# Third and last cross attention: keys split in two halves, values placed between, parts made by three engines

## The chip, the core and the metric

The kernel runs on one core of a Trainium2 chip as one launch. The core has TensorE (matmuls, into PSUM), VectorE, ScalarE, GpSimd and SyncE (SP), each with its own in-order stream of instructions; they wait for each other on semaphores. DMAs are issued by SP here, and a few by ScalarE, and run on 16 shared DMA engines. PSUM has eight banks of 512 float32 columns; SBUF holds everything else. The metric is the device time of the launch in microseconds.

## The reference

A perceiver: 256 queries of width 256 (x) run through four layers of cross attention against a fixed context of 4096 rows, self attention and a feed-forward part. The two cross attentions that matter here have 16 heads of width 16:

```python
q = (queries @ Wq + bq) -> 16 heads        # 256 x 16 each
k = (context @ Wk + bk) -> 16 heads        # 4096 x 16 each
v = (context @ Wv + bv) -> 16 heads
# layer 2: softmax over all 4096 scores of a query
out = softmax(q @ k.T * SCALE) @ v @ Wo + bo
# layer 3: only the 32 largest scores of each query and head count
topk_scores, idx = top_k(q @ k.T / SCALE, 32)
out = (softmax(topk_scores) @ v[idx]) @ Wo.T + bo
```

## The kernel before

Each cross attention is a call of `cross` (layers count from 0: the third is layer 2, the last layer 3; both take `biased_heads`). The context lies transposed in SBUF (`ctxT`) throughout. Scores are wanted to float32 precision from bf16 matmuls, so queries and keys are cut into three bf16 parts, which go to DRAM and come back stacked: six slots of 16 rows, 96 partitions by 4096 keys for one head (`stack_keys`, three DMAs of 384, 256 and 128 KB; `stack_queries`, six DMAs). The head's maxima later sit in three more partitions of the queries' stack (96 to 98), against rows of ones in the keys' stack, so one matmul gives scores with the maximum taken off.

**Split part** (`split_columns`, L1405 to L1467). 18 items: two of queries (256 wide), sixteen of keys (two halves of heads by eight cuts of 512 keys). TensorE projects an item into one of banks 0 to 3 (L1477). ScalarE copies it twice with the bias, in float32 and in bf16 (L1440, L1441); VectorE subtracts, casts and subtracts again (L1456 to L1458) for the other two parts; SP stores three parts (L1465), with a ring of five. Between items stand value projections (`Values.make`, L1507, and the copy `Values.keep`, L1514): 16 of 32 in layer 2, 26 in layer 3. The block ends when the last store has landed (L1467).

**Layer 2, `exponentials`.** SP loads ten stacks at once, ScalarE issues the query loads, GpSimd fills the ones with a memset (L1577), six more values are made, then the first maxima: 64 score tiles of the first four heads, three banks at a time (L1589), VectorE taking one maximum over three banks (L1700), a value every second step or so. Then the main loop: exponentials on ScalarE, maxima of the next four heads on VectorE.

**Layer 3, `largest`.** A block of scores is one head and 128 queries: eight cuts of 512 keys, in three PSUM banks (L2238). VectorE takes the largest eight of 128 columns at a time (MAX8, L2423), 32 per block, and nine more instructions (L2436, L2438) find the 32 largest of a block while the next one is scanned. TensorE goes by half blocks (`at`); `LAG` = 7 half blocks behind the scores comes the second pass. GpSimd makes a head's thresholds (L2384 to L2390), TensorE turns them (`turn`, L2246), ScalarE puts them into the queries' stack (`place`, L2350), TensorE shifts scores by them (`shift`, L2252), ScalarE eases (L2333, L2337), TensorE pushes (L2277), ScalarE takes exponentials (L2346). VectorE's first instruction is the negation of an identity (L2447). Each engine's order is written out by hand in these functions.

## Time and profile before

| | us |
|---|---|
| median of 3 runs (2247.55 to 2257.39) | 2254.6 |
| profiled execution, its own time | 2254.4 |
| its span, first to last instruction | 2252.6 |
| TensorE busy | 1726.4 |
| VectorE busy | 1331.6 |
| ScalarE busy | 967.0 |
| GpSimd busy | 389.1 |
| third cross attention, split part to first maxima's end | 1127.7 to 1236.5 |
| last cross attention, split part | 1577.0 to 1637.0 |

Matmuls overlap, so TensorE's busy time says little about how near it is to its peak; where an engine's idle time lies, and what ended it, says more. In the names, `I-11445ks` is the stack of keys in layer 2, `I-15887ks` that of layer 3, `I-11020part` and `I-15408part` are the parts.

### The profile page before, as it was taken

What the parts mean: (1) busy time and instruction counts of PE and PEld (TensorE: products, weight loads), DVE (VectorE), ACT (ScalarE), POOL (GpSimd) and SP (SyncE); (2) the same over time, 40 slices, a digit from 0 to 9 for tenths busy, and PEclk for the clock granted to TensorE, in tenths of its full rate; (3) what the DMA queues carried; (4) which work ended last, traced back from release to release, by engine and by line L of the source; (5) the groups of instructions that cost most, each with busy time, mean ns of one, the idle gap of its engine ahead of it and who ended that gap; (6) DMA issues with size and microseconds to landing.
All of it is one profiled execution on the core that took longest, in us unless ns stands there. A gap on an engine that the chain in (4) does not pass through costs nothing. (4 is left out here: it accounts for less than half of the span.)

```text
span 2252.6 us, 31446 instructions
## 1 busy us (share of the span) xinstructions
PE 1726.4 (77%) x11498; PEld 1072.0 (48%) x11528; DVE 1331.6 (59%) x3315; ACT 967.0 (43%) x1499; POOL 389.1 (17%) x245
## 2 busy tenths in 40 slices
PE   4648998947469995479986999357958898856499
PEld 3434554536335554368853555224624444434288
DVE  3948882558578843232256884152589999947400
ACT  1423666414416672011141667121517887834132
POOL 2661000003440000000005000000026556510000
PEclk9869999778789995589988999679969999977599
DMA  4164310001472201324149120512341122000332
GB/s 126 50 144 80 57 29 13 7 22 29 127 132 45 42 1 48 123 75 160 62 133 152 33 54 1 215 34 90 116 78 37 36 44 43 15 3 1 113 112 80
DMA packets 97451, 155.50 MB, mean 69 GB/s; under 512 B 19573, under 2 KB 80840, under 8 KB 90763
## 3 DMA queue, kind: packets, MB, share of 16 engines
q1 hardware_dynamic: 96523, 150.28, 26.2%
q10 hardware_dynamic: 768, 3.15, 0.9%
q8 instruction: 94, 1.54, 0.3%
q14 instruction: 66, 0.54, 0.1%
HBM read 126.39 MB, written 27.00 MB: 68 GB/s over the span
## 5 line engine op out<-in xcount | busy, mean ns | idle before, releaser
L1507 PE MATMUL psum<-area,ctxT 128*128 128x256 f32 x512 | 146.7, 426 | 41.6 <-PEq L97 40.8
L2252 PE MATMUL psum<-I-15882qs,I-15887ks 99*128 99x256 bf16 x872 | 133.8, 276 | 32.2 <-ACT I-15900pT L2346 27.0
L2346 ACT ACTIVATE I-15900pT<-psum 128x1024 f32<-128x1024 f32 x128 | 127.4, 1023 | 58.5 <-PE psum L2277 53.8
L1685 ACT ACTIVATE I-6101pT<-psum 128x1024 f32<-128x1024 f32 x128 | 124.1, 1021 | 58.3 <-PE psum L1627 58.0
L1685 ACT ACTIVATE I-1118pT<-psum 128x1024 f32<-128x1024 f32 x128 | 124.1, 1021 | 57.4 <-PE psum L1627 57.0
L1685 ACT ACTIVATE I-11446pT<-psum 128x1024 f32<-128x1024 f32 x128 | 124.1, 1021 | 55.3 <-PE psum L1627 55.0
L1507 PEld LDWEIGHTS psum<-area,ctxT 128*128 128x128 f32 x512 | 109.4, 217 | 77.9 <-issue 58.0
L1710 DVE TENSOR_REDUCE I-6102pm<-psum 128x1 f32<-128x512 f32 x192 | 119.7, 683 | 17.3 <-PE psum L1604 17.3
L1710 DVE TENSOR_REDUCE I-1119pm<-psum 128x1 f32<-128x512 f32 x192 | 119.7, 683 | 16.0 <-PE psum L1604 15.9
L1710 DVE TENSOR_REDUCE I-11447pm<-psum 128x1 f32<-128x512 f32 x192 | 119.6, 683 | 14.5 <-PE psum L1604 14.4
L2252 PEld LDWEIGHTS psum<-I-15882qs,I-15887ks 99*128 99x128 bf16 x872 | 76.0, 98 | 100.0 <-ACT I-15900pT L2346 55.6
L2423 DVE MAX8 ctxT<-psum 128x8 f32<-128x128 f32 x512 | 112.4, 276 | 6.2 <-PE psum L2238 6.2
L2423 DVE MAX8 I-15888cand<-psum 128x8 f32<-128x128 f32 x512 | 113.6, 279 | 3.7 <-PE psum L2238 3.7
L2238 PE MATMUL psum<-I-15887ks,I-15882qs 96*128 96x512 bf16 x256 | 99.5, 409 | 20.6 <-DVE ctxT L2423 11.2
L2397 POOL TENSOR_SCALAR I-15899y<-I-15899y 128x1024 f32<-128x1024 f32 x30 | 83.2, 2772 | 111.6 <-ACT I-15899y L2333 111.6
L2337 ACT ACTIVATE I-15898r<-psum 128x1024 bf16<-128x1024 f32 x90 | 89.4, 1036 | 3.2 <-PE psum L2252 3.2
L1519 POOL MEMSET I-11017vp<- 128x512 f32 (+1 forms) x2 | 1.4, 770 | 482.7 <-POOLq L97 482.7
L1884 PE MATMUL psum<-area,ctxT 128*128 128x256 f32 x256 | 66.8, 415 | 13.4 <-ACT I-5297rows L1933 11.6
L2399 POOL TENSOR_TENSOR I-15900pT<-I-15900pT,I-15899y 128x1024 f32<-128x1024 f32 x30 | 71.0, 2368 | 6.7 <-ACT I-15900pT L2346 6.4
L1627 PE MATMUL psum<-I-6099qs,I-6100ks 99*128 99x256 bf16 x512 | 70.4, 279 | 0.4
L830 DVE TENSOR_TENSOR I-10147h<-I-10148a,psum 128x256 f32<-128x256 f32 x56 | 23.6, 421 | 79.3 <-ACT I-10148a L806 79.3
L806 ACT ACTIVATE I-10148a<-psum 128x256 f32<-128x256 f32 x56 | 21.5, 384 | 113.3 <-PE psum L771 113.3
(656 smaller groups left out, 3737.6 us busy)
## 6 DMA issues: line engine op xcount, KB each, us to landing
I-14438up_w<-in_L_ffn_w SPq DMA_DIRECT2D x8, 1024.0 KB, 11.0
I-14439down_w<-in_L_ffn_w SPq DMA_DIRECT2D x8, 1024.0 KB, 11.2
I-28568up_w<-in_L_ffn_w SPq DMA_DIRECT2D x8, 1024.0 KB, 5.1
I-28569down_w<-in_L_ffn_w SPq DMA_DIRECT2D x8, 1024.0 KB, 7.7
I-9909up_w<-in_L_ffn_w1T SPq DMA_DIRECT2D x8, 896.0 KB, 4.7
I-9910gated_w<-in_L_ffn_w3T SPq DMA_DIRECT2D x8, 896.0 KB, 7.4
I-9911down_w<-in_L_ffn_w2T SPq DMA_DIRECT2D x8, 896.0 KB, 9.4
key_parts<-I-256part SPq DMA_DIRECT2D x48, 128.0 KB
```

The lines of the kernel that those rows point to most:

```text
L1507: last = nc.tensor.matmul(bank[:, 0:D], self.core.ctxT[:, k, i * P:(i + 1) * P], self.w[:, k, :], start=k == 0, stop=k == DT - 1)
L1627: last = nc.tensor.matmul(core.bank[2 * (i % 2) + h // 2][:, (h % 2) * T:(h % 2 + 1) * T], ks[:, head % RING, k * P:(k + 1) * P], qs[:, he ...
L1685: nc.scalar.activation(pT[:, i % HELD, :].rearrange("p (a b) -> p a b", b=BANK), core.psum[:, 2 * (i % 2):2 * (i % 2) + 2, :], ACT.Exp, sc ...
L1710: nc.vector.tensor_reduce(pm[:, h * TT + t, c:c + 1], core.bank[4 + i % 3], AX.X, ALU.max).then_inc(*top.step())
L1884: last = nc.tensor.matmul(core.bank[i % 3][:, 0:D], src[:, k, at:at + P], weight[:, k, :], start=k == 0, stop=k == DT - 1)
L2238: nc.tensor.matmul(ring(place_of(i)), qs[0:STACK, h, t * P:(t + 1) * P], ks[0:STACK, h % KEYS, c * BANK:(c + 1) * BANK], start=True, stop= ...
L2252: last = nc.tensor.matmul(pair(j)[:, k // 2, (k % 2) * T:(k % 2 + 1) * T], ks[:, h % KEYS, (4 * i + k) * P:(4 * i + k + 1) * P], qs[:, h, ...
L2337: nc.scalar.activation(halves(r[:, j % 2, :]), pair(j), ACT.Relu, scale=-STEEP).then_inc(*eased.step())
L2346: nc.scalar.activation(halves(pT[:, j % HELD, :]), pair(j), ACT.Exp, scale=scale).then_inc(*weighed.step())
L2397: chain(nc.gpsimd.tensor_scalar(above, above, 0.0, None, ALU.is_ge))
L2399: nc.gpsimd.tensor_tensor(pT[:, j % HELD, :], pT[:, j % HELD, :], above, ALU.mult).then_inc(*picked.step())
L2423: last = nc.vector.max(cand(n)[:, 8 * j:8 * j + 8], sets[:, a, :, :])
```

## The change

Both cross attentions with `biased_heads` get a new split part, `split_first`, with ten items: the two of queries and the eight of the first half of heads. 24 of 32 values follow behind all ten. The parts of an item are made by three engines: ScalarE the high one, VectorE the difference (one instruction out of PSUM), ScalarE the middle one, GpSimd the last. The ring has four places and lies in the space of `pT`. SP issues the query loads behind the fourth item and three stacks behind the last store. The block ends without waiting for these loads.

The other eight key items stand in the next block: in layer 2 one in every second step of the first maxima, in layer 3 one or two at the end of each of the first six half blocks of scores; the last eight values stand there too. VectorE, ScalarE, GpSimd and SP get their share in their own orders. ScalarE waits for the last store before it writes to `pT`. In all four cross attentions the ones come by a DMA from a row in DRAM, which a new DMA fills in the second block of the program, in place of GpSimd's memset.

```diff
+class Split:
+    RING = 4
...
+    def project(self, pe, i, bank, behind):
+        emit, _, j, _, _ = self.items[i]
+        if behind is not None:
+            self.reached(pe, self.taken, behind + 1)
+        emit(j, self.core.bank[bank]).then_inc(*self.made.step())
+    def high(self, act, i, bank):
...
+        self.reached(act, self.made, i + 1)
+        if i >= self.RING:
+            self.reached(act, self.stored[r], 16 * PARTS * (i // self.RING))
+        self.core.nc.scalar.activation(self.part[:, 0, r, 0:width], self.core.bank[bank][:, 0:width], ACT.Identity,
+                                       bias=bias).then_inc(*self.whole.step())
+    def low(self, dve, i, bank):
...
+        self.reached(dve, self.whole, i + 1)
+        if i >= 2:
+            self.reached(dve, self.rest, i - 1)
+        self.core.nc.vector.scalar_tensor_tensor(out=self.left[:, i % 2, 0:width], in0=self.core.bank[bank][:, 0:width], scalar=bias,
+                                                 in1=self.part[:, 0, i % self.RING, 0:width], op0=ALU.add,
+                                                 op1=ALU.subtract).then_inc(*self.taken.step())
+    def mid(self, act, i):
...
+        self.core.nc.scalar.copy(self.part[:, 1, i % self.RING, 0:width], self.left[:, i % 2, 0:width]).then_inc(*self.middle.step())
+    def last(self, pool, i):
...
+        self.core.nc.gpsimd.tensor_tensor(part[:, 2, :], self.left[:, i % 2, 0:width], part[:, 1, :],
+                                          ALU.subtract).then_inc(*self.rest.step())
...
+EARLY = 24
+def split_first(core, split, n, queries, values, stacks, qs):
...
+            for i in range(n):
+                split.project(pe, i, bank=i % 4, behind=i - 4 if i >= 4 else None)
+            for v in range(EARLY):
+                values.make(pe, v, banks=(4, 5))
...
+            for i in range(n):
+                split.high(act, i, bank=i % 4)
+                if i >= 1:
+                    split.mid(act, i - 1)
+            split.mid(act, n - 1)
+            for v in range(EARLY):
+                values.keep(act, v, banks=(4, 5))
...
+            for i in range(n):
+                split.store(sp, i)
+                if i == queries + 1:
+                    split.all_stored(sp, queries - 1)
+                    stacks.load_queries(sp, qs, core.query_parts)
+            split.all_stored(sp, n - 1)
+            for h in range(3):
+                stacks.load(sp)
@@ exponentials, TensorE @@
                 for j in range(len(firsts)):
                     first_scores(j)
+                    for i in beside(j):
+                        split.project(pe, i, key_bank, behind=i - 1 if i > later[0] else None)
                     for v in values_beside(j):
@@ exponentials, VectorE @@
                     for j, cut in enumerate(firsts):
+                        for i in beside(j - 1):
+                            split.low(dve, i, key_bank)
@@ largest, TensorE, end of a half block @@
+                        for i in keys_beside(at):
+                            split.project(pe, i, i % 2, behind=i - 2 if i - 2 >= later[0] else None)
+                        for v in values_beside(at):
+                            values.make(pe, v, banks=(2, 3))
@@ largest, ScalarE @@
+                    for at in range(BESIDE):
+                        for i in keys_beside(at):
+                            split.high(act, i, i % 2)
+                        for v in values_beside(at):
+                            values.keep(act, v, banks=(2, 3))
+                        for i in keys_beside(at - 1):
+                            split.mid(act, i)
                     place(0)
+                    for i in keys_beside(BESIDE - 1):
+                        split.mid(act, i)
+                    split.all_stored(act, later[-1])
@@ largest, GpSimd @@
-                    nc.gpsimd.memset(ks[STACK:STACK + ROWS_M, :, :], 1.0).then_inc(*ones_in.step())
-                    pool.wait_ge(*ones_in.reached(1))
+                    for at in range(BESIDE - 1):
+                        for i in keys_beside(at):
+                            split.last(pool, i)
                     thresholds(0)
+                    for i in keys_beside(BESIDE - 1):
+                        split.last(pool, i)
@@ perceiver, second block @@
+                nc.vector.memset(core.ones16[:], 1.0).then_inc(*core.counter("ones_made").step())
...
+                sp.dma_start(core.one_rows.rearrange("(p c) -> p c", p=P),
+                             core.ones16[:]).then_inc(*core.counter("ones_out").step(16))
```

`BESIDE` is 6, and `keys_beside(at)` gives 1, 1, 2, 1, 1, 2 items for half blocks 0 to 5.

What stands on TensorE at the end of layer 2's split part and in its first maxima, before (L1477 key item, L1507 value, L1589 first scores; two matmuls are an item or a value, the profile counts them as four):

```order
898 L1477 MATMUL psum<-ctxT,area 128x512 x2
899 L1507 MATMUL psum<-area,ctxT 128x256 x2
900 L1477 MATMUL psum<-ctxT,area 128x512 x2
901 L1507 MATMUL psum<-area,ctxT 128x256 x2
902 L1477 MATMUL psum<-ctxT,area 128x512 x2
903 L1507 MATMUL psum<-area,ctxT 128x256 x2
904 L97 UNCONDITIONAL_BRANCH
905 L1579 UNCONDITIONAL_BRANCH
906 L1507 MATMUL psum<-area,ctxT 128x256 x12
907 L1589 MATMUL psum<-I-11445ks,I-11444qs 128x512 x9
908 L1507 MATMUL psum<-area,ctxT 128x256 x2
```

and now (L1572 query or key item, L1602 value, L1693 first scores):

```order
871 L1524 UNCONDITIONAL_BRANCH
872 L1572 MATMUL psum<-xnT,area 128x256 x4
873 L1572 MATMUL psum<-ctxT,area 128x512 x16
874 L1602 MATMUL psum<-area,ctxT 128x256 x48
875 L98 UNCONDITIONAL_BRANCH
876 L1683 UNCONDITIONAL_BRANCH
877 L1693 MATMUL psum<-I-11027ks,I-11026qs 128x512 x9
878 L1572 MATMUL psum<-ctxT,area 128x512 x2
879 L1602 MATMUL psum<-area,ctxT 128x256 x2
880 L1693 MATMUL psum<-I-11027ks,I-11026qs 128x512 x6
881 L1572 MATMUL psum<-ctxT,area 128x512 x2
882 L1693 MATMUL psum<-I-11027ks,I-11026qs 128x512 x3
```

The values stand together behind ten items, and every second step of the first maxima holds a key item.

On TensorE at the start of layer 3's scores, before (L2238 scores, L2246 turn, L2252 shift):

```order
1267 L97 UNCONDITIONAL_BRANCH
1268 L2220 UNCONDITIONAL_BRANCH
1269 L1507 MATMUL psum<-area,ctxT 128x256 x12
1270 L2238 MATMUL psum<-I-15887ks,I-15882qs 128x512 x25
1271 L2246 MATMUL psum<-ident,I-15896m 3x128 x2
1272 L2238 MATMUL psum<-I-15887ks,I-15882qs 128x512 x3
1273 L2252 MATMUL psum<-I-15882qs,I-15887ks 128x256 x4
1274 L2238 MATMUL psum<-I-15887ks,I-15882qs 128x512
```

and now, from the third half block to the sixth (L2378 scores, L1572 key items, L1602 values):

```order
1221 L1572 MATMUL psum<-ctxT,area 128x512 x4
1222 L1602 MATMUL psum<-area,ctxT 128x256 x4
1223 L2378 MATMUL psum<-I-15408ks,I-15407qs 128x512 x4
1224 L1572 MATMUL psum<-ctxT,area 128x512 x2
1225 L1602 MATMUL psum<-area,ctxT 128x256 x2
1226 L2378 MATMUL psum<-I-15408ks,I-15407qs 128x512 x4
1227 L1572 MATMUL psum<-ctxT,area 128x512 x2
1228 L1602 MATMUL psum<-area,ctxT 128x256 x2
1229 L2378 MATMUL psum<-I-15408ks,I-15407qs 128x512 x4
1230 L1572 MATMUL psum<-ctxT,area 128x512 x4
1231 L1602 MATMUL psum<-area,ctxT 128x256 x4
1232 L2378 MATMUL psum<-I-15408ks,I-15407qs 128x512
```

Where scores stood alone, key items and values stand between half blocks.

On GpSimd at the start of layer 3's scores, before (a memset, then the first head's thresholds):

```order
74 L2373 UNCONDITIONAL_BRANCH
75 L2402 MEMSET I-15887ks 3x16384
76 L2384 TENSOR_TENSOR I-15893gap<-I-15890top 128x2
77 L2385 ISA
78 L2385 TENSOR_SCALAR I-15893gap<-I-15893gap 128x2
```

and now:

```order
74 L2524 UNCONDITIONAL_BRANCH
75 L1499 TENSOR_TENSOR I-15409pT<-I-15409pT 128x512 x6
76 L2535 TENSOR_TENSOR I-15748gap<-I-15745top 128x2
77 L2536 ISA
78 L2536 TENSOR_SCALAR I-15748gap<-I-15748gap 128x2
79 L2537 TENSOR_TENSOR I-15749low<-I-15748gap,I-15745top 128x2
80 L2538 CAST I-15751m<-I-15749low 128x2
81 L2539 TENSOR_TENSOR I-15750rest<-I-15749low,I-15751m 128x2
82 L2540 CAST I-15751m<-I-15750rest 128x2
83 L2541 TENSOR_TENSOR I-15751m<-I-15750rest,I-15751m 128x2
84 L1499 TENSOR_TENSOR I-15409pT<-I-15409pT 128x512 x2
```

Six last parts stand ahead of the first thresholds in place of the memset, and two behind them.

## Rows read from the trace of the kernel before

Rows of busy time read: stretch, its length, then for TensorE matmuls, weight loads, VectorE, ScalarE, GpSimd the busy us and instructions, then granted TensorE clock (1.00 is 2.4 GHz, 0.50 is 1.2 GHz), DMA engines' mean busy share, GB/s. Timeline rows: start us, us, engine, line, operation, out<-in, count, and in brackets the idle time before and what ended it. Waits: who waited for whom, us in total, times, longest. Groups: busy us, mean ns of one, idle us before them.

**Rows 1.** Busy time by stage, the third and the last cross attention, core 0

```profile
1127.00:1181.00 54.00, 46.01 (x137) 27.73 (x136) 31.22 (x55) 26.66 (x53) 1.39 (x2) 0.91 0.42 131
1181.00:1198.00 17.00, 7.06 (x24) 5.63 (x24) 0.00 (x0) 2.24 (x6) 16.88 (x1) 0.70 0.96 148
1198.00:1236.00 38.00, 28.37 (x104) 13.24 (x104) 35.32 (x22) 3.84 (x11) 17.35 (x1) 0.91 0.94 162
1577.00:1637.00 60.00, 53.55 (x177) 34.62 (x177) 31.27 (x55) 29.88 (x62) 1.43 (x3) 0.96 0.37 114
1654.00:1690.00 36.00, 23.97 (x66) 7.01 (x68) 35.35 (x170) 6.84 (x8) 1.40 (x7) 0.55 0.22 38
1700.00:1800.00 100.00, 90.29 (x756) 45.86 (x759) 97.68 (x458) 80.36 (x92) 59.23 (x56) 1.00 0.20 41
```

**Rows 2.** Timeline, third cross attention, split part (start, us, engine, line)

```profile
1127.72 3.75 PE L1477 MATMUL psum<-xnT,area 128*128 128x256 f32 x8 [0.70 <-PEq L97]
...
1145.37 0.69 ACT L1440 ACTIVATE I-11018full<-psum,area 128x512 f32<-128x512 f32 x1 [1.05 <-PE psum L1477]
...
1145.96 0.68 ACT L1441 ACTIVATE I-11020part<-psum,area 128x512 bf16<-128x512 f32 x1
1146.03 1.88 PE L1477 MATMUL psum<-ctxT,area 128*128 128x512 f32 x4
...
1147.75 1.03 PE L1507 MATMUL psum<-area,ctxT 128*128 128x256 f32 x4
```

**Rows 3.** Timeline, third cross attention, from the hand-over to the first maxima's end

```profile
1181.16 7.06 PE L1507 MATMUL psum<-area,ctxT 128*128 128x256 f32 x24 [7.45 <-PEq L97]
...
1198.59 2.74 PE L1589 MATMUL psum<-I-11445ks,I-11444qs 96*128 96x512 bf16 x6 [10.37 <-DMA I-11444qs<-query_parts]
...
1205.77 30.64 DVE L1700 TENSOR_REDUCE I-11447pm<-psum 128x3 f32<-128x1536 f32 x19 [0.59 <-PE psum L1589]
...
1236.45 0.22 DVE L1703 TENSOR_REDUCE I-11448m<-I-11447pm 128x8 f32<-128x64 f32 x1
```

**Rows 4.** Waits of the DMA queue's own engine, SP, 1120 to 1260

```profile
SPq L1467 <- DMA key_parts<-I-11020part: 2.7, 1, 2.7
```

**Rows 5.** Busy time in two short stretches of the third cross attention

```profile
1184.00:1186.00 2.00, 2.00 (x10) 1.69 (x9) 0.00 (x0) 0.98 (x3) 2.00 (x1) 0.88 0.89 115
1205.00:1210.00 5.00, 3.82 (x18) 1.87 (x17) 4.41 (x4) 0.75 (x2) 5.00 (x1) 1.00 1.01 179
```

**Rows 6.** Timeline, last cross attention, from the split part's end to the first thresholds

```profile
1632.11 1.80 SPq L1465 DMA_DIRECT2D key_parts<-I-15408part  x3
...
1636.95 13.75 POOL L2402 MEMSET I-15887ks<- 3x16384 bf16 x1 [58.57 <-POOLq L97]
...
1637.00 13.76 DVE L2447 TENSOR_SCALAR I-15897minus<-ident 128x128 bf16<-128x128 bf16 x1 [4.92 <-PEq L97]
1654.01 2.20 PE L2238 MATMUL psum<-I-15887ks,I-15882qs 96*128 96x512 bf16 x4 [9.18 <-DMA I-15882qs<-query_parts]
...
1654.65 6.82 DVE L2423 MAX8 ctxT<-psum 128x8 f32<-128x128 f32 x34 [3.90 <-PE psum L2238]
...
1677.52 0.20 POOL L2384 TENSOR_TENSOR I-15893gap<-I-15890top 128x2 f32<-128x2 f32 x1 [26.82 <-DVE I-15890top L2436]
...
1679.19 0.20 POOL L2390 TENSOR_TENSOR I-15896m<-I-15895rest,I-15896m 128x2 bf16<-128x2 f32 x1
```

**Rows 7.** Groups of instructions by form, GpSimd and VectorE, whole program

```profile
L1982 POOL TENSOR_TENSOR I-5309part<-I-5308full,I-5309part 128x512 bf16<-128x512 f32 x8 | 13.4, 1681 | 13.0 <-ACT I-5309part L1945 13.0
...
L819 DVE SCALAR_TENSOR_TENSOR x<-psum,I-28567gate,x 128x256 f32<-128x256 f32 x16 | 7.7, 484 | 105.5 <-PE psum L783 105.5
...
L2444 DVE SCALAR_TENSOR_TENSOR I-15900pT<-psum,I-15900pT 128x1024 f32<-128x1024 f32 x8 | 9.4, 1219 | 9.9 <-ACT I-15900pT L2346 9.9
```

**Rows 8.** Timeline, first cross attention, GpSimd

```profile
130.53 1.16 POOL L1982 TENSOR_TENSOR I-256part<-I-255full,I-256part 128x512 bf16<-128x512 f32 x1 [1.88 <-ACT I-256part L1945]
```

**Rows 9.** DMA issues, third cross attention, first DMA of a stack

```profile
I-11445ks<-key_parts SPq DMA_DIRECT2D x16, 384.0 KB, 15.7
```

315 lines of the change are left out of this document (188 added, 127 removed).

## Prediction

> **What bounds the kernel now.** I read the table by stages first [rows 1]. Only the third and the last cross attention are touched in earnest, and each begins with a part that splits queries and keys (54 and 60 us), then a gap of 17 us in which TensorE works for 7 us and the DMA engines are busy at 0.96, then the scores. Next the timeline of the split part [rows 2]: a key item costs TensorE 1.72 us (1147.75 less 1146.03) and a value item 0.86 us, back to back; ScalarE and VectorE wait for it. So TensorE bounds the split part: 2 queries, 16 keys and 16 values (26 in the last). Then the hand-over [rows 3]: block entered at 1181.1, first score at 1198.6, the queries' and the first stack's way through DRAM and back. From there VectorE bounds: one maximum over three banks per 1.66 us ((30.64 - 0.69) / 18), done at 1236.45. In the last attention it is the same up to the first score at 1654.0 [rows 6], and after it VectorE is at 97.7 of 100 us [rows 1]: a block of 32 MAX8 and its nine finds is 45 instructions, so 9.6 us (97.7 / 458 x 45), and whatever stops VectorE there is paid in full. All times below are against the profiled execution, 2254.4 us (span 2252.6), which lies on the median of the runs, 2254.6.
>
> **The split part, both attentions.** T is its first matmul (1127.7 and 1577.0). Removed from it: 8 key items, 13.8 us of TensorE. Values: 24 now, behind the ten items and not between them. An item's chain is made, high part on ScalarE (0.68, at a pace of 0.59, [rows 2]), difference on VectorE, middle part on ScalarE (as wide, so taken the same), last part on GpSimd, three DMAs on SP (1.80, [rows 6]). The difference is a form the trace lacks in this size; a scalar_tensor_tensor out of PSUM takes 0.484 at 256 columns and 1.219 at 1024 [rows 7], so 0.73 at 512, at a pace of 0.67. GpSimd's subtraction of this very form takes 1.16 alone [rows 8] and 1.68 on average beside a VectorE with two inputs in SBUF [rows 7]; I take 1.2, since VectorE's other input is now in PSUM, and keep 1.7. A store's landing: SP waited 2.7 us for the last one [rows 4]; I take 2.5.
> The start is at half clock as before (3.75 us for two query items [rows 2]); the last key is made at T + 18.3. But the ring of parts has four places: item i + 4 waits until item i has landed, and ScalarE does high(i + 1) ahead of mid(i). Round that ring: 3c = 0.59 + 0.59 + 1.2 + 1.8 + 2.5 + 0.2, so c = 2.3 us an item, against 1.8 for SP's issue and 1.72 for TensorE. Behind item 3, SP also issues six query loads, 2.7 us. Walking the ten items through, with both, high(0) to high(9) start at T + 2.1, 3.8, 6.4, 8.1, 9.8, 12.4, 14.9, 16.7, 21.3 and 23.1 (from the fifth on each at the landing of the one four before; SP issues queries from 14.2 to 16.9 and the fifth item behind them), ScalarE is through with mid(9) at T + 25.5 and the last store lands at T + 31.8. TensorE has made two values by T + 20 and waits for ScalarE; from T + 25.5 the other 22 take 22 x 0.86 = 18.9 us. It has idled 5.5 us, so I add 2.2 for a cold start: at 1181.1, after 7.5 us idle, the granted clock was half and rose inside 1184 to 1186 [rows 5]. Then one copy (0.4) and the change of block (0.7): T + 47.7. Queries are long in, and the three stacks are issued from T + 31.8 on; 1.2 MB of queries and first stack took at most 17.5 us before under ten stacks' load [rows 3], and 384 + 256 + 128 KB need 4.8 us at the 162 GB/s of [rows 1], so the first is in by T + 41. Hence first scores at 1175.4 instead of 1198.6 (**23.2 us** early) and at 1624.7 instead of 1654.0 (**29.3 us**, since 26 values and not 16 went there before).
>
> **Third attention, first maxima.** Added: VectorE eight differences, 8 x 0.67 = 5.4 us, all on the path. TensorE: in every second step one key item. From the release by a maximum, three scores, key and value make 0.64 + 1.72 + 0.86 and the next three scores 0.64, 3.9 us; VectorE needs 2 x 1.66 + 0.67 = 4.0. It just hides; I add 0.4. The cold start of the scores goes (37.9 us from the first score to 1236.45, against 0.75 + 21 x 1.66 + 0.69 = 36.4): 1.5 back. Stores and stack loads share SP's queue and the DMA engines, which carry 162 GB/s here [rows 1]; eight stores and five stacks are 7.1 MB, 44 us at that rate in a stretch of 42, but the stack they end with is needed only afterwards, and ScalarE's wait for the last store falls about where its first exponential does. GpSimd's memset of 34 us goes; nobody waited for it. Sum: 23.2 - 5.4 - 0.4 + 1.5 = **18.9 us** won.
>
> **Last attention, first six half blocks.** Here the key items (1, 1, 2, 1, 1, 2) and as many values stand between one half block of scores and the next. A cut is four MAX8 of 0.20 (34 in 6.82, [rows 6]), 0.8 us, with two finds of 0.35 1.5. VectorE has at most three cuts in store: 2.4 us without finds, 4.5 with. One key and one value cost 2.6 + 0.4 for the next score. Walking through, in us from the first score: TensorE is done with the extra work of the six at 4.1, 8.1, 15.6, 21.2, 25.9 and 34.8; VectorE has emptied the ring at 3.5, 8.3, 15.2, 20.9, not at all, and 32.5, and gets the next cut 0.3 behind TensorE: waits of 0.9, 0.2, 0.8, 0.6 and 0 us, and 2.7 behind the sixth, where 5.2 us of TensorE stand against 2.4 of store and one difference. Differences: 8 x 0.67 = 5.4. **Then the queues.** GpSimd is in order and does last(5) before thresholds(0); last(5) waits for mid(5), which ScalarE does behind the copies of the sixth half block. Thresholds take 1.9 us (1677.52 to 1679.39 [rows 6]): 35.3 + 0.6 + 1.2 + 1.9 = 39.1, and TensorE's turn(0) waits for them with one cut of the fourth block made, which VectorE finishes at 36.7; the next one is there at 40.0: 3.3 us of VectorE. Last, ScalarE waits before its first ease until the last store has landed: low(7) at 42.9 (a cut and two differences later), then mid 0.9, last 1.2 twice, two issues of 1.8, landing 2.5: 50.3; TensorE stands at push(0) behind it and VectorE runs dry after two cuts of the second half: 5 us, and 1.2 more while ScalarE loads its table and catches up. That half clock returns in these idle stretches is 1 us. Sum: 5.4 + 2.5 + 2.7 + 3.3 + 5.0 + 1.2 + 1.0 = 21.1, so **8.2 us** of the 29.3 stay. VectorE's negation, 13.76 us beside GpSimd's memset [rows 6], would stand ahead of the first score now; the memset is gone, and it should take under 0.5.
>
> **Start and the other two attentions.** One more memset, wait and DMA in the second block: SP issues at 0.6 us each [rows 6] and the block ends with it: 0.7 lost (0 to 3 if SP's queue is full). The ones arrive by DMA there instead of by memset, behind four stacks, used 35 us later: nothing.
>
> **Sum:** 2254.4 - 18.9 - 8.2 + 0.7 = **2228 us**.
>
> **A rule to weigh.** VectorE's negation took as long as the memset it lay beside (13.76 and 13.75 us, [rows 6]). The Trainium skill, SBUF — State Buffer, section "SBUF: two separate sides", says that the shared pair of ports is a lock held for the whole instruction, against VectorE operations in a 2-port mode or with two SBUF inputs; so by that rule the negation agrees, and GpSimd's new work would hold up neither the maxima nor the differences, which read PSUM. Were it to hold the differences up too, 16 of them by up to 1.16 us would add 19 us.
>
> **Rivals.**
> *The stalls don't count* (2212 us): TensorE gets ahead, or stores land sooner, and of the 21.1 us only the differences remain, 15.7 less. For it: ring and banks leave slack that I walked through. Against: turn(0) and the first ease wait by the order of the queues, whatever the speeds.
> *Stores land slowly* (2249 us): the queries' 768 KB go ahead of stores in the same queue, and the first DMA of a stack took 15.7 us median to land [rows 9]. At a landing of 7 us the ring gives 3.8 us an item, 1.4 x 6 = 8.4 us later in each attention, and 4.5 more at ScalarE's wait: 21. For it: SP alone now issues queries, stores and stacks. Against: 2.7 in [rows 4]. That the early start is not there at all, the change not doing what it says, is this with a landing of over 12 us.
> *Half clock* (2275 us, the slower one): TensorE at 1.2 GHz beside VectorE's stages. The place is the first maxima and the six half blocks. In the last attention 8 x 1.72 + 8 x 0.86 = 20.6 us more; in the third two steps need 6 x 0.43 + 3.44 + 1.25 = 7.3 us against 4.0, 8 x 3.3 = 26. It decides once over 27 of those 47 us are paid, that is when the clock is half for more than about half of both stretches. For it: 0.55 granted over 1654 to 1690 [rows 1]. Against: 1.00 in 1205 to 1210 with TensorE 3.8 of 5 us busy [rows 5], and both stretches now begin right behind the values and are fuller. Beside this stands a statement of the Trainium skill, TensorE: Matmul & The Clock Gate, "A second HAM failure mode: psum-queue depth-cycling", that short pauses between groups of matmuls going round PSUM banks can make the clock swing between its levels.
>
> **How the numbers follow.** Forecast 0.58; stalls don't count 0.14; slow landing 0.15; half clock 0.06; 0.07 for something I don't see, half of it on either side. Forecast's own bounds: GpSimd at 1.7 and the landing 1 us more cost some 6 us; differences at 1.05 (as with two SBUF inputs) 6; no cold start of the values 4 better; stalls 5 either way: 2215 to 2240. To hold the time 8 in 10 I take in the first rival and most of the second: 2210 to 2248. A measurement of this kernel can tell about 0.5% (11 us) from no change. Faster by more than that (below 2243): 0.58 + 0.14 + 0.05 + 0.02 = 0.79; within: 0.13; slower: 0.08.
>
> **What would show it.** First scores 47.7 us behind the first matmul of each split part, with values as the last thing in it; 42 us from there to the last first maximum (41.5 to 43); in the last attention about 20 us more than before from the first score to the fifth block of MAX8, with a wait of TensorE for GpSimd ahead of turn(0) and one of ScalarE for a landing. Wrong: SP or a landing as the last thing in the split part; granted clock below 0.9 in the first maxima; VectorE waiting in the third attention.

## The result, and the profile after

The changed kernel takes **2244.7 us** (median of 7 runs, 2242.5 to 2249.8), the kernel before 2254.6 beside it: a ratio of **0.996** (95% interval 0.9946 to 0.9974). The forecast was 2228, a gain of 26 us; 10 were measured, inside the range but less than half of what was forecast. The profiled execution after has a span of 2248.0 us against 2252.6. It took 2249.8 us, the longest of the seven and 5.1 over their median, while the one before lies on its median: what follows is read from these two, so it accounts for a gain of 4.6 us and not of 10.

First where the stages begin: the statistics of the layer norm that opens each block, in the program's order (behind the durations stand the starts of the first and the last of the two instructions), from the third cross attention on:

```profile
L216 DVE BATCH_NORM_STATS2 I-10968stats<-x x2: 409/418/428, 1122.6 to 1122.9; 128x6 f32<-128x256 f32 x2
L216 DVE BATCH_NORM_STATS2 I-14446stats<-x x2: 409/418/428, 1427.5 to 1427.8; 128x6 f32<-128x256 f32 x2
...
L216 DVE BATCH_NORM_STATS2 I-15350stats<-x x2: 408/418/428, 1570.7 to 1571.0; 128x6 f32<-128x256 f32 x2
L216 DVE BATCH_NORM_STATS2 I-27299stats<-x x2: 408/418/428, 2014.5 to 2014.8; 128x6 f32<-128x256 f32 x2
```

In the kernel before the same four stand at 1123.6, 1432.4, 1572.7 and 2019.4. So the third cross attention fell from 308.8 to 304.9 us and the last from 446.7 to 443.8: 3.9 and 2.9 won, where 18.9 and 8.2 were forecast. Stages whose code stays the same move too, between single executions: in all later profiles, which have the same code there, the first cross attention takes 370.9 to 374.7 us (372.8 before) and the second 351.5 to 358.0 (358.6 before). Part of that goes with TensorE's clock: of 102 executions of the kernel before, timed beside the experiments, the 28 with a mean granted clock of 0.868 or more have a median of 2247.8 us, the 34 with 0.864 or less one of 2257.2. So a difference of 2 us in one stage of one profile is not a finding; below I use pieces of the attentions, several of which repeat in runs that do not touch them.

The split part of the third attention after, timeline of all engines (start, duration, engine, line; in brackets the idle time ahead and what ended it):

```profile
1141.05 2.72 SPq L1624 DMA_DIRECT2D I-11026qs<-query_parts  x6
...
1143.81 15.98 SPq L1506 DMA_DIRECT2D key_parts<-I-11028pT  x18
...
1151.74 0.69 ACT L1478 ACTIVATE I-11028pT<-psum,area 128x512 bf16<-128x512 f32 x1 [6.10 <-DMA key_parts<-I-11028pT]
...
1156.15 20.98 PE L1602 MATMUL psum<-area,ctxT 128*128 128x256 f32 x88 [9.31 <-ACT I-11025vp L1609]
...
1163.05 4.03 SPq L1389 DMA_DIRECT2D I-11027ks<-key_parts  x9
...
1178.00 1.46 PE L1693 MATMUL psum<-I-11027ks,I-11026qs 96*128 96x512 bf16 x6 [0.87 <-PEq L98]
```

The working had walked this ring item by item: the first seven high parts of ScalarE start within 0.4 us of it, the eighth 1.2 us later. The ninth starts 25.2 us behind the first matmul (1126.5), where 21.3 stood: it waited 6.10 us for a landing of the fifth item's store, which SP issued right behind the six query loads. All else follows: TensorE idle 9.31 us between its second and third value, the stacks issued 36.5 us behind the first matmul and not 31.8, the first score at 51.5 and not 47.7. It is 19.6 us earlier than before, relative to the layer norm, not 23.2.

Then the first maxima, same view:

```profile
1186.30 0.75 DVE L1486 SCALAR_TENSOR_TENSOR I-11028pT<-psum,area,I-11028pT 128x512 f32<-128x512 f32 x1 [2.36 <-ACT I-11028pT L1478]
...
1197.84 4.73 SPq L1506 DMA_DIRECT2D key_parts<-I-11028pT  x3
...
1209.52 0.69 ACT L1478 ACTIVATE I-11028pT<-psum,area 128x512 bf16<-128x512 f32 x1 [4.96 <-DMA key_parts<-I-11028pT]
...
1210.24 0.75 DVE L1486 SCALAR_TENSOR_TENSOR I-11028pT<-psum,area,I-11028pT 128x512 f32<-128x512 f32 x1 [3.01 <-ACT I-11028pT L1478]
...
1214.88 0.69 ACT L1478 ACTIVATE I-11028pT<-psum,area 128x512 bf16<-128x512 f32 x1 [3.23 <-DMA key_parts<-I-11028pT]
...
1219.12 0.69 ACT L1478 ACTIVATE I-11028pT<-psum,area 128x512 bf16<-128x512 f32 x1 [2.12 <-DMA key_parts<-I-11028pT]
...
1227.88 0.22 DVE L1820 TENSOR_REDUCE I-11359m<-I-11358pm 128x8 f32<-128x64 f32 x1
...
1231.80 2.63 SPq L1389 DMA_DIRECT2D I-11027ks<-key_parts  x6
1232.41 1.28 ACT L1800 ACT_TABLE_LOAD   x1 [5.10 <-PE psum L1733]
```

From the first score to 1227.88 are **49.9 us**, where [rows 3] had 37.9 and the forecast 42.2. ScalarE waits 4.96, 3.23 and 2.12 us for stores to land, VectorE 3.01 and 1.28 behind it, and SP itself takes 4.73 us to issue three DMAs that take 1.8 elsewhere. The first item costs VectorE 2.36 us, by the clock. The last store has landed when SP goes on at 1231.80. ScalarE's table load, which in the kernel before ran during the last maxima (1235.89), stands behind that wait in its order and now starts at 1232.41, when the first shifted scores are there too; so the first exponential is late by the load's 1.28 us at least.

The table by stretches for the first maxima and the 15 us behind them, after (columns: stretch, length, busy us of PE, PEld, DVE, ACT, POOL, granted clock, DMA share, GB/s), and the kernel before behind its maxima:

```profile
1178.00:1188.00 10.00, 8.79 (x22) 4.11 (x23) 5.98 (x5) 1.47 (x3) 0.00 (x0) 0.66 0.00 0
1227.90:1232.90 5.00, 3.05 (x17) 2.14 (x18) 2.27 (x7) 0.49 (x1) 0.00 (x0) 0.50 0.20 62
1232.90:1242.90 10.00, 10.00 (x53) 4.10 (x54) 5.78 (x10) 6.26 (x7) 0.00 (x0) 0.57 0.83 152
```

```profile
1236.40:1241.40 5.00, 2.97 (x18) 1.98 (x19) 2.31 (x8) 1.69 (x2) 0.00 (x0) 0.77 0.00 0
1241.40:1251.40 10.00, 9.91 (x88) 4.76 (x86) 9.22 (x15) 6.74 (x8) 0.00 (x0) 0.94 0.01 2
```

Full clock is 2.4 GHz, 1.00; at 0.50 it is 1.2. Behind the maxima the clock was 0.77 and 0.94 before and is 0.50 and 0.57 now; the first group of scores and exponentials, from the end of the first maxima to the next, takes **51.5 us** for 47.9. The remaining groups take 148.1 us in both.

The last attention after:

```profile
1599.95 0.69 ACT L1478 ACTIVATE I-15409pT<-psum,area 128x512 bf16<-128x512 f32 x1 [6.13 <-DMA key_parts<-I-15409pT]
...
1627.24 0.20 DVE L2601 TENSOR_SCALAR I-15752minus<-ident 128x128 bf16<-128x128 bf16 x1 [23.82 <-PEq L98]
...
1627.39 0.81 PE L2378 MATMUL psum<-I-15408ks,I-15407qs 96*128 96x512 bf16 x3 [0.87 <-PEq L98]
...
1664.85 0.50 DVE L2577 MAX8 I-15743cand<-psum 128x8 f32<-128x128 f32 x2 [4.53 <-PE psum L2378]
...
1669.59 0.50 DVE L2577 MAX8 I-15743cand<-psum 128x8 f32<-128x128 f32 x2 [3.13 <-PE psum L2378]
...
1680.53 1.94 ACT L2481 ACTIVATE I-15753r<-psum 128x1024 bf16<-128x1024 f32 x2 [7.77 <-DMA key_parts<-I-15409pT]
...
1684.03 0.89 DVE L2577 MAX8 I-15743cand<-psum 128x8 f32<-128x128 f32 x4 [6.58 <-PE psum L2378]
```

The same wait of 6.13 us in the ring (against [rows 6], the first score comes 24.6 us earlier, not 29.3). The negation takes 0.20 us for the 13.76 of [rows 6]. VectorE stands 4.53 us behind the sixth half block, 3.13 at the first transposition and 6.58 behind ScalarE's wait of 7.77 for the last landing. From the first score to the end are 387.1 us against 365.4 before: 21.7 more, where 21.1 was foretold (21.7 to 23.1 with the later runs that don't touch this piece).

### The profile page after: what moved, and what is told of

It is laid out like the page before. It is cut to its first block and busy times, and to the rows that moved or that the text cites. A ratio compares the mean times of both kernels' runs of the same rounds, so it can differ in the third digit from the quotient of the medians.

```text
span 2248.0 us, 31485 instructions
## 1 busy us (share of the span) xinstructions
PE 1725.7 (77%) x11528; PEld 1073.2 (48%) x11528; DVE 1282.0 (57%) x3244; ACT 968.2 (43%) x1499; POOL 312.5 (14%) x277
## 3 DMA queue, kind: packets, MB, share of 16 engines
q8 instruction: 94, 1.54, 0.3%
## 5 line engine op out<-in xcount | busy, mean ns | idle before, releaser
L1602 PE MATMUL psum<-area,ctxT 128*128 128x256 f32 x512 | 139.4, 420 | 47.2 <-PEq L98 27.4
L2392 PE MATMUL psum<-I-15407qs,I-15408ks 99*128 99x256 bf16 x872 | 133.5, 276 | 40.7 <-ACT I-15409pT L2490 27.3
L2490 ACT ACTIVATE I-15409pT<-psum 128x1024 f32<-128x1024 f32 x128 | 127.5, 1023 | 57.8 <-PE psum L2419 53.1
L1800 ACT ACTIVATE I-6108pT<-psum 128x1024 f32<-128x1024 f32 x128 | 124.1, 1021 | 58.3 <-PE psum L1733 57.9
L1800 ACT ACTIVATE I-1124pT<-psum 128x1024 f32<-128x1024 f32 x128 | 124.1, 1021 | 56.7 <-PE psum L1733 56.3
L1800 ACT ACTIVATE I-11028pT<-psum 128x1024 f32<-128x1024 f32 x128 | 124.1, 1021 | 53.9 <-PE psum L1733 53.5
L1602 PEld LDWEIGHTS psum<-area,ctxT 128*128 128x128 f32 x512 | 108.3, 214 | 74.2 <-issue 35.0
L1827 DVE TENSOR_REDUCE I-11358pm<-psum 128x1 f32<-128x512 f32 x192 | 119.8, 684 | 17.6 <-PE psum L1708 17.5
L1827 DVE TENSOR_REDUCE I-6109pm<-psum 128x1 f32<-128x512 f32 x192 | 119.8, 684 | 17.3 <-PE psum L1708 17.3
L1827 DVE TENSOR_REDUCE I-1125pm<-psum 128x1 f32<-128x512 f32 x192 | 119.8, 684 | 15.7 <-PE psum L1708 15.6
L2577 DVE MAX8 I-15743cand<-psum 128x8 f32<-128x128 f32 x512 | 113.9, 281 | 20.6 <-PE psum L2378 20.6
L2378 PE MATMUL psum<-I-15408ks,I-15407qs 96*128 96x512 bf16 x256 | 92.7, 388 | 7.4 <-DVE I-15743cand L2577 6.5
```

Of the source, the lines that this page charges most:

```text
L1602: last = nc.tensor.matmul(bank[:, 0:D], self.core.ctxT[:, k, i * P:(i + 1) * P], self.w[:, k, :], start=k == 0, stop=k == DT - 1)
L1800: nc.scalar.activation(pT[:, i % HELD, :].rearrange("p (a b) -> p a b", b=BANK), core.psum[:, 2 * (i % 2):2 * (i % 2) + 2, :], ACT.Exp, sc ...
L1827: nc.vector.tensor_reduce(pm[:, h * TT + t, c:c + 1], core.bank[4 + i % 3], AX.X, ALU.max).then_inc(*top.step())
L2378: nc.tensor.matmul(ring(place_of(i)), qs[0:STACK, h, t * P:(t + 1) * P], ks[0:STACK, h % KEYS, c * BANK:(c + 1) * BANK], start=True, stop= ...
L2392: last = nc.tensor.matmul(pair(j)[:, k // 2, (k % 2) * T:(k % 2 + 1) * T], ks[:, h % KEYS, (4 * i + k) * P:(4 * i + k + 1) * P], qs[:, h, ...
L2490: nc.scalar.activation(halves(pT[:, j % HELD, :]), pair(j), ACT.Exp, scale=scale).then_inc(*weighed.step())
```

## The experiments

All ratios are to the kernel before, beside it on the same chip; the changed kernel stands at 0.996. The pieces, in us, of each profiled execution, "to score" counted from the layer norm; the forecast has 51.8, 42.2 and 47.9, and 52.0 and 386.5 in the last. How far a piece scatters can be read where a run does not touch it: 54.8 to 55.4, 49.1 to 49.9 and 50.4 to 51.6 in the third (after, e4, e6), and in the last 53.9 to 56.7 and 387.1 to 388.5 (after, e5, e14). A profiled execution can also lie off the median of its kernel: by 5.1 us above for the changed kernel, by 10.4, 8.4 and 7.3 below for e8, e5 and e17. So pieces say where time goes, and ratios how much of it.

| run | ratio | third: to score | first maxima | first group | third | last: to score | rest | last |
|---|---|---|---|---|---|---|---|---|
| before | 1 | 75.0 | 37.9 | 47.9 | 308.8 | 81.3 | 365.4 | 446.7 |
| after | 0.996 | 55.4 | 49.9 | 51.5 | 304.9 | 56.7 | 387.1 | 443.8 |
| e1 queries behind | 0.992 | 51.1 | 49.4 | 50.4 | 299.2 | 50.1 | 387.0 | 437.1 |
| e2 sixteen early | 0.992 | 48.5 | 46.7 | 51.3 | 294.6 | 49.7 | 391.1 | 440.8 |
| e7 both | 0.991 | 46.2 | 48.4 | 51.3 | 294.0 | 46.7 | 393.5 | 440.2 |
| e4 own parts | 0.9955 | 55.2 | 49.1 | 50.4 | 303.1 | 54.8 | 384.1 | 438.9 |
| e6 keys in five | 0.992 | 55.1 | 49.9 | 51.6 | 304.5 | 54.8 | 381.1 | 435.9 |
| e5 stacks by GpSimd | 1.0005 | 54.9 | 53.7 | 51.5 | 308.1 | 54.4 | 387.9 | 442.3 |
| e9 two stacks beside | 0.992 | 51.1 | 47.0 | 51.6 | 297.8 | 50.3 | 388.3 | 438.6 |
| e16 ones ahead | 0.994 | 54.8 | 45.1 | 50.5 | 298.8 | 53.5 | 388.7 | 442.2 |
| e19 ones wide | 0.998 | 55.3 | 51.4 | 50.6 | 305.4 | 54.8 | 388.7 | 443.5 |
| e14 busy turn | 0.996 | 54.9 | 49.6 | 51.5 | 304.1 | 53.9 | 388.5 | 442.4 |
| e8 ones alone | 1.004 | 74.8 | 38.1 | 49.3 | 310.3 | 82.8 | 364.1 | 446.9 |
| e10 all, 24 | 0.988 | 46.9 | 46.9 | 50.4 | 292.7 | 50.1 | 379.9 | 430.0 |
| e11 all, 20 | 0.988 | 45.6 | 49.2 | 49.3 | 292.7 | 47.1 | 383.2 | 430.4 |
| e13 stacks apart | 0.987 | 46.1 | 45.3 | 52.3 | 291.8 | 49.8 | 379.6 | 429.4 |
| e12 all, busy turn | 0.985 | 46.6 | 47.1 | 46.7 | 289.0 | 49.7 | 382.2 | 431.9 |
| e15, stacks ahead | 0.985 | 45.9 | 49.0 | 46.7 | 289.8 | 50.0 | 382.2 | 432.2 |
| e17, and ones ahead | 0.988 | 45.7 | 49.4 | 46.9 | 290.0 | 49.7 | 381.8 | 431.5 |
| e18, three ahead | 0.986 | 46.3 | 45.3 | 46.7 | 286.5 | 49.4 | 383.1 | 432.5 |

### Query loads behind the stores (e1)

```diff
             for i in range(n):
                 split.store(sp, i)
-                if i == queries + 1:
-                    split.all_stored(sp, queries - 1)
-                    stacks.load_queries(sp, qs, core.query_parts)
+            split.all_stored(sp, queries - 1)
+            stacks.load_queries(sp, qs, core.query_parts)
```

> The six loads of the query parts are issued by SyncE behind the stores of all ten early items, no longer behind the fourth. Theory A (the store landings stand in SyncE's one queue, and the loads delay them): ScalarE's ninth `high` no longer waits 6.1 us for the store of the fifth item but about 2 us, as at its seventh and eighth (1.9 and 1.6 us), so it starts about 4 us earlier in both attentions; the idle time of TensorE ahead of its third value falls from 9.3 and 9.7 us to 5 to 6, and the first scores come 3 to 4 us earlier each: 6 to 8 us in all, 2237 to 2239 us. Rival B (the landing of the fifth item's store is slow for itself, with or without loads ahead): the wait stays 6 us, and the time stays within 2 us of the changed kernel's 2244.7.

Measured 2235.3 us, ratio 0.9924 (0.9901 to 0.9947). Timeline of e1:

```profile
1143.96 0.69 ACT L1478 ACTIVATE I-11028pT<-psum,area 128x512 bf16<-128x512 f32 x1 [1.10 <-DMA key_parts<-I-11028pT]
...
1148.66 0.69 ACT L1478 ACTIVATE I-11028pT<-psum,area 128x512 bf16<-128x512 f32 x1 [1.23 <-DMA key_parts<-I-11028pT]
...
1154.88 3.06 SPq L1623 DMA_DIRECT2D I-11026qs<-query_parts  x6
...
1173.88 1.45 PE L1692 MATMUL psum<-I-11027ks,I-11026qs 96*128 96x512 bf16 x6 [0.87 <-PEq L98]
```

The ring now turns at 2.3 us an item (two items from the first row to the second), which is what the working had computed for it; the first score is 51.1 us behind the layer norm (forecast 51.8). Theory A holds, rival B is out; the 2235.3 us lie somewhat under the 2237 to 2239 expected. Six loads that take 2.7 us to issue, put ahead of one store, had cost 4.3 us here and 3.8 to 6.6 in the last attention: the ring's wait came ahead of TensorE's values, and these ahead of the scores.

### Fewer early values (e2, e7)

```diff
-EARLY = 24
+EARLY = 16
```

> Sixteen in place of 24 value tiles ahead of the first scores in both attentions, the other sixteen beside the first maxima and in the first six half blocks. Theory A (the key stacks of the first head have landed before the values end, about 1171 against 1177.2 us in the third attention and 1616 against 1626.5 in the last, so the values hold the first scores): eight values of 0.86 us fewer ahead, first scores 6 to 7 us earlier in each attention, of which the further values beside the maxima take back 0 to 3 us: 2232 to 2241 us. Rival C (TensorE is the bound beside the first maxima, where it runs at 0.60 to 0.72 of its clock): all of the 6.9 us per attention come back as longer maxima and half blocks, and the time is 2243 to 2248.

> Query loads behind the ten stores and sixteen early values together. Apart they gave ratios of 0.9924 and 0.9923, against 0.996 of the changed kernel. If the two act in series (the loads put back where the values begin, the eight values fewer what stands behind that): first scores about 4 us and 7 us earlier, 0.9885 to 0.9895 (about 2228 us). Rival F (with fewer values the first stack's landing holds the first scores, issued only behind the last store's landing): with the query loads ahead of the stacks too, the two gains overlap and the ratio stays at 0.9905 to 0.992.

e2: 2234.9 us, 0.9923 (0.9902 to 0.9944), as theory A had it. In the third attention both pieces gained, the first score by 6.9 and the first maxima by 3.2; rival C is out there. In the last, the score comes 4.2 to 7.0 earlier and VectorE's waits beside the half blocks give 2.6 to 4.0 back. e7: 2232.0 us, 0.991 (0.9888 to 0.9931), against 0.9924 and 0.9923 apart: rival F by the time. In the last attention the first stack's landing now holds the score, and half clock follows:

```profile
1604.86 2.18 PE L2377 MATMUL psum<-I-15408ks,I-15407qs 96*128 96x512 bf16 x4 [4.11 <-DMA I-15408ks<-key_parts]
```

```profile
1606.00:1611.00 5.00, 4.87 (x8) 2.32 (x8) 2.75 (x14) 0.51 (x1) 0.00 (x0) 0.50 0.87 149
```

### The last attention's waits (e4, e6)

e4 gives the three parts a space of their own, and ScalarE waits for the last part to be made, not to land. e6 alters where the late keys stand:

```diff
-    keys_beside = lambda at: share(later, at)
+    keys_beside = lambda at: later[len(later) * at // 5:len(later) * (at + 1) // 5] if 0 <= at < 5 else later[0:0]
```

> Last attention alone: the three parts lie in a space of their own, no longer in the probabilities' buffer, so ScalarE does not wait there for the last store to land, only for the last part to be made. Theory A (that wait is on the path): ScalarE's 7.77 us ahead of its first `ease` fall to under 2.5, VectorE's 6.58 us behind it to under 2, and the time falls by 4 to 5 us to about 2240. Rival E (the time comes back later, since VectorE's backlog at that place is caught up anyway or the first probabilities wait for TensorE next): the waits fall, yet the time stays at 2243 to 2246.

> Last attention alone: the eight late key items stand beside five half blocks (1, 2, 1, 2, 2), none beside the sixth, so GpSimd makes the thresholds of head 0 behind all its parts and the last store is issued a half block (about 5.5 us) earlier. Theory A (the items of the sixth half block cost VectorE 4.5 us behind it, 3.1 us at the first transposition and most of the 6.6 us at ScalarE's wait for the last landing): these 14.2 us fall to 7 to 10, since the fifth half block now has the two items; the ratio to the kernel before falls from 0.996 to 0.993 or 0.994. Rival E (the same work is only waited for a half block earlier): VectorE's waits over the six half blocks and the first transposition sum to the same within 2 us, ratio 0.995 to 0.997.

e4: 2242.4 us, 0.9955 (0.994 to 0.9971): VectorE's 6.58 us fell to 0.60 and ScalarE waits for no landing there. Of these 6 us the rest of the attention got 3.0 back (387.1 to 384.1; 4.4 against the slowest untouched run): one earlier wait grew from 0.91 to 2.60. That lies between theory A and rival E, and the total moved less than the two intervals are wide, so the time does not tell them apart. e6: 2233.8 us, 0.9923 (0.990 to 0.9946), the rest 381.1. VectorE in e6:

```profile
1663.15 0.50 DVE L2577 MAX8 I-15743cand<-psum 128x8 f32<-128x128 f32 x2 [1.75 <-PE psum L2378]
...
1671.19 0.89 DVE L2577 MAX8 I-15743cand<-psum 128x8 f32<-128x128 f32 x4 [1.50 <-PE psum L2378]
```

Taking the two items out of the sixth half block cut three waits at once, each behind the other in GpSimd's and ScalarE's order: of 4.53, 3.13 and 6.58 us there are 1.75, none and 1.50 left. Other waits grew (1.97 and 1.87 in earlier half blocks); in all, those of over half a microsecond from the first score to this place sum to 10.7 us against 17.6, and the rest of the attention is 6.0 shorter. Theory A holds, with a sum of 3.3 us for these three where it expected 7 to 10. The ratio moved by 8 us; part of that is scatter.

### Who issues the stacks, and how many (e5, e9)

e5 moves `load_ones` and heads 3 to 7 from SP to GpSimd, ahead of its parts; e9 has e1's order and `if stacks.loaded < 5` for `if stacks.loaded < NH // DT`.

> Third attention alone: the stacks of heads 3 to 7 and the rows of ones are issued by GpSimd ahead of its parts, not by SyncE between the stores. Theory A (the stack loads in SyncE's queue delay the issue and the landing of the stores): ScalarE's waits of 4.96, 3.23 and 2.12 us for landings in the first maxima go or fall under 1 us each, VectorE's waits of 3.0 and 1.3 us behind them go, the first maxima take 44 to 46 us in place of 49.9, and the time is 3 to 6 us under the changed kernel's, a ratio of 0.993 to 0.9945 to the kernel before. Rival D (the landings are late because the loads and the stores share the DMA engines, whoever issues them): the waits stay within 1 us, and the ratio stays at 0.995 to 0.997; higher if GpSimd's issues hold up its parts.

> As the run with the query loads behind the stores, and in the third attention only the stacks of heads 3 and 4 go out between the late stores; those of heads 5 to 7 go out behind the last store's landing. Theory D (the loads fill the DMA engines, share 0.9 to 1.0, and the store landings wait for them, whoever issues them: GpSimd's issue made one wait of 10.8 us): ScalarE's waits for landings (5.04 and 2.94 us there) fall to under 1 us from the third late item on, VectorE's waits in the first maxima from 7.0 to under 4 us, the first maxima from 49.4 to 45 to 46.5 us, the third attention 3 to 4 us shorter than the 299.2 us of that run; ratio to the kernel before 0.9905 to 0.9915 where that run had 0.9924. Rival H (the wait is a store's own latency in a ring of four places): waits within 1 us, third attention within 1 us, ratio 0.992 to 0.993. Either way the later groups have their stacks in time, 12 us a head against about 4 us of transfer.

e5: 2253.8 us, 1.0005 (0.9986 to 1.0024), scattered over 2242.7 to 2264.0. GpSimd and ScalarE in e5:

```profile
1175.49 7.45 POOL L1389 DMA_DIRECT2D I-11027ks<-key_parts  x15
...
1206.01 0.69 ACT L1491 ACTIVATE I-11028pT<-psum,area 128x512 bf16<-128x512 f32 x1 [10.81 <-DMA key_parts<-I-11028pT]
```

GpSimd issues fast enough, but the wait for a landing became 10.81 us. Theory A (it is SP's queue) fell. The wait did not stay within 1 us either, as rival D had it, but more than doubled, and the maxima took 53.7 us. The run moved the rows of ones too, ahead of the five stacks, so it does not tell which of these loads does the harm. e9: 2237.1 us, 0.9924 (0.990 to 0.9949). The first maxima fell by 2.4 us against e1 and the third attention by 1.4, less than D asked, and one wait of 5.14 us stayed: the sixth late item (the expectations miscounted it as the fifth) needs the ring place of the *second* late store:

```profile
1183.30 0.48 SPq L1414 DMA_DIRECT2D I-11027ks<-one_rows  x1
...
1185.56 1.81 SPq L1506 DMA_DIRECT2D key_parts<-I-11028pT  x3
...
1201.37 0.69 ACT L1478 ACTIVATE I-11028pT<-psum,area 128x512 bf16<-128x512 f32 x1 [5.14 <-DMA key_parts<-I-11028pT]
```

Fewer stacks, and that store still took 14 us from issue to landing. That turned the question to the one transfer ahead of it that all these runs had in common, the rows of ones at 1183.30.

### The ones (e16, and e8 for the ones alone)

```diff
             for h in range(3):
                 stacks.load(sp)
+            stacks.load_ones(sp)
...
                     split.store(sp, i)
-                    if i == later[0]:
-                        stacks.load_ones(sp)
```

> The changed kernel, with only the rows of ones (240 KB that fill three partitions) issued behind the first three stacks, ahead of the first scores, no longer between the first late store and the stack of head 3, in both attentions. Theory O (this one transfer keeps few DMA engines busy for long, and every later store waits for them in the queue): in the third attention ScalarE's wait of 4.96 us at its fifth late item falls to under 2, the issue of the third late store (4.73 us) to under 2.5, and the first maxima from 49.9 to 46.5 to 48; ratio to the kernel before 0.994 to 0.995 where the changed kernel had 0.996. Rival P (it is the stacks' 768 KB each): the wait stays at 4 to 5 us, and so does the time.

2239.0 us, 0.9942 (0.9923 to 0.9962). SP in e16, a late store and the stack behind it:

```profile
1193.71 1.81 SPq L1506 DMA_DIRECT2D key_parts<-I-11028pT  x3
1195.56 1.41 SPq L1389 DMA_DIRECT2D I-11027ks<-key_parts  x3
```

Theory O holds: all five stacks still go out between the stores, each store is issued in 1.81 us, and no wait of ScalarE for a landing is left in the first maxima, which take 45.1 us instead of 49.9. Rival P, the stacks, is out as the cause in this place. In the last attention ScalarE's wait for the last landing stayed (7.42 us for 7.77). VectorE waits in e16's first maxima at the first late item alone, for 3.2 us:

```profile
1182.18 0.75 DVE L1486 SCALAR_TENSOR_TENSOR I-11028pT<-psum,area,I-11028pT 128x512 f32<-128x512 f32 x1 [2.36 <-ACT I-11028pT L1478]
1183.73 3.42 DVE L1816 TENSOR_REDUCE I-11360pm<-psum 128x3 f32<-128x1536 f32 x2 [0.80 <-PE psum L1692]
```

e19 keeps the ones in their old place and changes only the shape of the transfer:

```diff
-        ones = self.core.one_rows.rearrange("(r s) -> r s", s=S).unsqueeze(1).to_broadcast([ROWS_M, self.ring, S])
-        eng.dma_start(self.keys[STACK:STACK + ROWS_M, :, :], ones).then_inc(*self.ones_in.step(16))
+        cut = self.ring * S // 16
+        for r in range(STACK, STACK + ROWS_M):
+            row = self.keys[r:r + 1, :, :].rearrange("p r s -> p (r s)").rearrange("p (c e) -> p c e", c=16)
+            ones = self.core.one_rows[0:cut].unsqueeze(0).unsqueeze(1).to_broadcast([1, 16, cut])
+            eng.dma_start(row, ones).then_inc(*self.ones_in.step(16))
```

> The changed kernel, the rows of ones at their old place between the first late store and the stack of head 3, but each of the three rows as a transfer of its own with sixteen pieces as its outermost dimension (16 x 5 KB in the third attention), where one transfer had the three partitions outermost: the same 240 KB, two issues more. Theory R (the shape of the transfer leaves few engines with its bytes, and the stores wait for these): no wait of ScalarE for a landing over 1 us in the first maxima of the third attention, SP's issue of the third late store 1.8 us in place of 4.73, first maxima 45 to 46.5 us, ratio 0.994 to 0.9945, as with the ones ahead of the scores (45.1 us, 0.9942). Rival S (a transfer at this place delays the stores by its bytes or its place in the queue, whatever its shape): a wait of 3 to 5 us stays at the sixth late item, first maxima 48.5 to 50, ratio 0.9955 to 0.9965. Beside it a rule of the Trainium skill, DMA: Bandwidth & Descriptors, section "Why a DMA increments its semaphore by 16 and not by 1": a copy is spread over the largest number of engines up to sixteen that divides the slowest dimension of both its patterns, which is three for the old shape and sixteen for the new; by that rule it is theory R.

2249.1 us, 0.9982 (0.9964 to 0.9999), no faster than the changed kernel (the two intervals overlap); ScalarE waits 4.10, 5.22 and 3.37 us, 12.7 in all against 10.3, and the first maxima take 51.4 us against 49.1 to 49.9. Theory R falls: spread wider, the transfer does no less harm. Stretches behind the ones, in the kernel after, in e19 and in e16 (the last two columns are DMA share and GB/s):

```profile
1195.00:1198.00 3.00, 2.67 (x8) 1.27 (x9) 3.00 (x4) 0.62 (x1) 1.16 (x1) 1.00 1.01 95
```

```profile
1190.00:1195.00 5.00, 4.39 (x15) 1.83 (x14) 5.00 (x5) 1.61 (x3) 1.70 (x2) 1.00 1.54 70
```

```profile
1194.00:1197.00 3.00, 3.00 (x13) 1.45 (x12) 3.00 (x3) 1.55 (x3) 0.49 (x1) 1.00 0.94 253
```

Where the ones go through, packets take long and move little: 95 GB/s at a share of 1.01, and 70 at 1.54 in e19, where e16 moves 253 at 0.94. (A share over 1 means that the times of packets on one engine overlap.) These are the thinnest stretches; over 12 us from the issue of the ones it is 166 GB/s at 0.97 in the kernel after and 91 at 0.99 in e19, and over 12 us from the issue of the first late stack in e16, without the ones, 225 at 0.90. So something at one end of this transfer is slow. The Trainium skill, SBUF — State Buffer, section "Door 1: The DMA port swizzle (why `[64,N]` ≈ `[32,N]`)", says that a transfer's rate depends on how many of sixteen ports its partitions reach; the three partitions here, 96 to 98, reach one by its formula. Both rows fit that, e19 too, where the share rose and the rate did not; but the 240 KB also come from one short row of DRAM, and no run here tells the two ends apart.

> The kernel before with one part of the change alone: the rows of ones come by DMA from a row written at the start, in place of GpSimd's memset in each attention. The changed kernel was 1.9 us faster in the first cross attention, whose code has only this part of the change. If the memset delayed something there (VectorE and GpSimd share a port): 1 to 3 us over the three attentions, less 1.0 us at the start: ratio 0.999 to 1.0. Rival G (the 1.9 us are scatter between executions): the first cross attention takes its 372.8 us within 0.7, and the ratio is 1.0 to 1.001. The negation's 13.76 us beside the memset in the last attention fall to 0.2 us, at no gain, since VectorE waits there for the first scores anyway.

e8 has the kernel before with the ones by DMA. Its profiled execution (2250.7 us) shows the first cross attention at 371.6 us, 1.2 under the kernel before, where rival G allowed 0.7; but over all later profiles this stage takes 370.9 to 374.7, so the 1.9 us are scatter, as G says. Both ratios expected were wrong: the other eight runs lie at 2260.0 to 2263.6, ratio 1.0043 (1.0027 to 1.0059), slower by 6.7 us in the medians and by 10 in the ratio. Their mean granted clocks are 0.860 to 0.867 (0.869 in the one profiled), but the kernel before has a median of 2254.7 at such clocks, so that accounts for little. What makes them slower does not show in the one execution profiled; this stays open. The rows of ones by DMA, a part of the change that the forecast put at 0.7 us, may thus cost more than that in the changed kernel too.

### The clock at the turn (e12, e14)

```diff
+                fill(16)
                 turn(0)
+                fill(8)
```

`fill` issues matmuls on query data into a bank that nobody reads. e10 is the run with all parts together that e12 builds on: e1's order, 16 early values in the third and 24 in the last, e9's two stacks, e6's shares, e4's space and a tiny exponential ahead of ScalarE's wait, so that the table is loaded by then. e11 has 20 in the last.

> All that has helped, together: query loads behind the stores; sixteen early values in the third attention and 24 in the last; two stacks only between the late stores; keys beside five half blocks; parts of the last attention in their own space; in the third attention ScalarE's table for the exponential loaded ahead of its wait for the last landing. By the stages measured apart: third attention 308.8 less 14.8 (queries and sixteen), less 3 (stacks), less 1.3 (table) = 289.7; last 446.7 less 9.6 (queries behind), less 7.9 (keys in five), less 1 (what is left of the wait of 1.5) = 428.2. That is 37.6 us under the kernel before, 27 to 31 where gains overlap (the stack's landing holds the first scores of the third): ratio 0.984 to 0.988, about 2222 us.

> The same with twenty early values in the last attention. With 24 the last value ended after the first stack landed; with sixteen the stack's landing held the first scores (wait of 4.1 us) and TensorE then ran at half clock for 5 us. If twenty lies at the crossing: first scores 1 to 3 us earlier than with 24, values beside the half blocks cost VectorE 0.5 to 1.5 us more: within 1.5 us of the run with 24, on either side. If the landing holds them already: 0 to 2 us slower.

> As the run with all parts together (24 early values in the last attention), plus idle work: 16 matmuls of 128 by 256 on data of the queries ahead of the first transposition of the third attention and 8 behind it, written to a bank that nothing reads. There TensorE stands idle 1.7 and 0.9 us, and behind it the granted clock was 0.50 to 0.69 over 12 us, and the first group's scores and exponentials took 51.5 us, where the kernel before had 0.77 to 0.94 and 47.9. Theory K (TensorE's idle time at the turn makes the clock fall): with the idle time filled the granted clock stays at 0.9 to 1.0, the first group takes 48 to 49, the third attention is 2 to 3 us shorter. Rival L (the clock falls there for another reason, for one since the loads of three stacks run at the same time, DMA share 0.9 to 1.0): clock and group as they were within 1 us, or 0.3 us longer by the added work.

> The changed kernel as it was timed, with the idle work at the turn of the third attention alone (16 and 8 matmuls of 128 by 256 that nothing reads). There the granted clock behind the turn was 0.50 over 5 and 0.57 over 10 us, and the first group took 51.55 us against 47.94 in the kernel before. Theory K (TensorE's idle time at the turn made the clock fall, whatever else was changed): granted clock 0.9 to 1.0 there, first group 47 to 48.5, the third attention 3 to 4.5 us shorter, ratio to the kernel before 0.994 to 0.9945 where the changed kernel had 0.996. Rival M (it took the earlier values and the stacks' order too, since in the changed kernel ScalarE's first exponential is late by the landing of the last store anyway): first group 49.5 to 51.5, ratio 0.995 to 0.9965.

e10: 2223.6 us, 0.9882 (0.985 to 0.9914), e11 2223.5, 0.9877 (0.9846 to 0.9908), near what was expected; 24 or twenty early values make no difference to the last attention (430.0 and 430.4). e12: 2215.9 us, **0.9854** (0.9827 to 0.9881). The stretches behind the turn in e12:

```profile
1213.80:1218.80 5.00, 4.65 (x40) 3.12 (x38) 3.16 (x9) 2.76 (x4) 0.00 (x0) 1.00 0.83 166
1218.80:1223.80 5.00, 4.93 (x44) 2.56 (x46) 4.58 (x8) 3.58 (x5) 0.00 (x0) 1.00 1.05 182
```

The granted clock stays at 1.00 while the DMA share is 0.83 and 1.05, so rival L is out: with TensorE's idle 1.7 and 0.9 us filled, the first group took 46.7 us for 50.4, where e10 had a clock of 0.61 and 0.68 over the first 5 and the next 10 us. It repeats: 46.7 to 46.9 in the four runs with all parts and the work at the turn, 49.3 to 52.3 in the three without it. In the changed kernel itself, e14, the same work gave nothing: 2246.4 us, 0.996 (0.9948 to 0.9972), first group 51.5. Why, its rows tell:

```profile
1229.24 1.28 ACT L1808 ACT_TABLE_LOAD   x1 [4.80 <-DMA key_parts<-I-11028pT]
...
1231.61 0.61 PE L1739 MATMUL psum<-I-11026qs,I-11027ks 99*128 99x256 bf16 x4 [1.36 <-ACT I-11028pT L1808]
```

```profile
1223.00:1228.00 5.00, 4.66 (x40) 3.54 (x39) 3.57 (x8) 0.37 (x1) 0.00 (x0) 1.00 0.34 112
1233.00:1243.00 10.00, 10.00 (x67) 4.47 (x69) 6.32 (x11) 4.68 (x6) 0.00 (x0) 0.70 0.57 103
```

The clock is 1.00 through the turn, and falls to 0.70 behind 1.36 us in which TensorE waits for the first exponential, late by the last landing and the table load. Theory K fell here and rival M came: by these rows one idle time took the other's place. No run fills this last pause, so that part is argued. Nor are the pauses the whole of it: in the kernel before TensorE pauses at the turn for 2.10 and 0.87 us as well (2.09 and 0.87 after), and the clock behind them was 0.77 and 0.94; in e8, which has the same turn, 0.79 and 0.76, with a first group of 49.3 us. Why the same pauses cost more in some executions stays open.

### The queue once more (e13, e15, e17, e18)

Four orders of SP around the late stores, on e10 (e13) and e12 (the others). e13: four stacks ahead, ones and head 4 behind the sixth late store. e15: five stacks ahead, ones behind the first late store. e17: five stacks and the ones ahead. e18: three stacks and the ones ahead, heads 3 to 7 between the stores, as in e16.

> As the run with all parts together, but the stack of head 3 goes out in both attentions with the first three, ahead of the first scores, and in the third attention the ones and the stack of head 4 go out behind the sixth late store; between the stores of the first five late items no load stands. Theory D' (a store's landing waits for the loads issued just ahead of it in the queue: 14 to 15 us for the second late item's, behind head 3's 768 KB): ScalarE's wait of 3.67 us for a landing goes, VectorE's waits in the first maxima sum to 2 us less, third attention 1 to 2.5 us shorter. Rival H (the landing is slow for its own 1 KB rows): the wait stays. The last attention: 0 to 1 us shorter, or up to 1 us longer where four stacks delay the first.

> The run with all parts together and the idle work at the turn, and the stacks of heads 0 to 4 of the third attention (0 to 3 of the last) go out ahead of the first scores, so that between the late stores only the rows of ones go. Theory D' with K: no wait of ScalarE over 1 us for a landing in the first maxima (3.86 us with two stacks between) nor at the first exponential (5.93 us with the stack of head 4 between the last stores), the clock stays at 1.0 behind the turn, third attention 286 to 288 us against 289.0; last attention as in the run with the stacks apart, 429 to 430. Ratio 0.9835 to 0.9850. Rival (five stacks ahead hold the landing of the first late store, which the fifth late item waits for): wait of 1 to 4 us there and no gain, 0.985 to 0.9865.

> The run with all parts, the turn filled and the stacks ahead (ratio 0.9848), with the rows of ones too ahead of the first scores, behind those stacks. In that run a wait of 4.10 us for a landing was left, of the store issued behind the ones, with a DMA share of 0.27 to 0.5 in the stretch, and none was left where the ones went out late. Theory O: no wait of ScalarE for a landing over 1 us in the first maxima, nor at the first exponential; VectorE's waits there sum to 3 us less; third attention 285.5 to 287.5 us against 289.8; ratio 0.9825 to 0.9845. Rival P: wait of 3 to 4 us stays, ratio 0.984 to 0.9855.

> All parts with the filled turn, and the order of the queue that was best: three stacks, then the rows of ones, ahead of the first scores, and the stacks of heads 3 to 7 one by one between the late stores, as in the run that moved the ones alone (no wait for a landing there, first maxima 45.1 us). Theory O: no wait of ScalarE over 1 us for a landing in the first maxima of the third attention; first maxima 44 to 45.5 us with sixteen early values (46 to 48 in the other runs with all parts), third attention 286 to 288 us against 289.0 to 290; last attention 429 to 432; ratio 0.982 to 0.985. Rival Q (the ones behind three stacks hold the landing of the first late store, as they did behind five stacks, since with sixteen values the first late store comes 8 us earlier): one wait of 2 to 4 us, ratio 0.9845 to 0.9865.

ScalarE's waits for a landing in e13, e15 and e17:

```profile
1218.80 1.94 ACT L1800 ACTIVATE I-11030pT<-psum 128x1024 f32<-128x1024 f32 x2 [5.93 <-DMA key_parts<-I-11030pT]
```

```profile
1196.16 0.69 ACT L1478 ACTIVATE I-11030pT<-psum,area 128x512 bf16<-128x512 f32 x1 [4.10 <-DMA key_parts<-I-11030pT]
```

```profile
1191.91 0.69 ACT L1478 ACTIVATE I-11030pT<-psum,area 128x512 bf16<-128x512 f32 x1 [4.17 <-DMA key_parts<-I-11030pT]
```

In e15 the wait stands behind the ones, though no stack went out between the stores (4.10). In e17, with five stacks and the ones ahead, it stays (4.17), so theory O fell there; whether the ones or the stacks ahead of them hold that store, this run does not tell. In e13 the ones go out late: none in the maxima (45.3 us), but 5.93 at the first exponential, so the third attention won 0.9 us where theory D' asked 1 to 2.5. In e18 there is no such wait, maxima 45.3, group 46.7, third attention 286.5 us, 22.3 under the kernel before, as theory O had it. Its ratio lies outside the 0.982 to 0.985 expected, and e15's third attention, 289.8 us, outside 286 to 288. In total: e13 2220.3, 0.9868 (0.9839 to 0.9897); e15 2220.3, 0.9848 (0.9834 to 0.9863); e17 2225.4, 0.988 (0.9858 to 0.9903); e18 2220.0, 0.9856 (0.9834 to 0.9878). These totals and e12's overlap; e12 and e18 are both faster than the changed kernel and the one before, by about 1 and 1.5%.

## Why the prediction came out at less than half

Three steps failed: the landing of 2.5 us taken for every store of the ring, the landings put at nothing, and the ones left out, in the first maxima of the third attention, and half clock put at nothing around these maxima.

**The third attention (18.9 forecast, 3.9 measured; 15.0 missing).** By pieces: start 3.6, first maxima 7.7, first group 3.6, the rest 0.1.

1. *The ring, in "Walking the ten items through"*: right in its mechanism, its period (2.3, seen in e1) and its order, but the landing of 2.5 us from [rows 4] was taken for every store. That was a store that nothing stood ahead of. Behind the queries it took 6; this term was mis-sized by 3.6 us here and by 4.7 in the last attention (1.9 to 4.7 with the scatter), and e1 gave back 4.3, and 3.8 to 6.6. The rival "stores land slowly" named this cause, the queries ahead of the stores, and its 2249 lies nearest to the result; but it had every store land late, at 8.4 us an attention, where only the one behind the queries did.
2. *"Third attention, first maxima"*, the stretch of 42 us: the step failed. The working saw that stores and loads filled the DMA engines, and took that to matter only at the end. There it was about right (the last landing at 1231.80, the first shifted scores 0.6 us behind it). What it put at nothing are the landings in between, and the ones are in none of its sums here: it counts "eight stores and five stacks", and says "used 35 us later: nothing" of the other two attentions. When a load is needed is not what it costs: the ones stood ahead of the second late store, and a ring of four places passed its wait on. Moving them alone gave 4.8 us of the first maxima (e16), of which VectorE's waits of 3.01 and 1.28 are 4.3; making them wider did not (e19).
3. *Half clock*: the cold start of the scores was credited as gone (1.5 us), since they begin right behind the values. It was not gone: 0.66 granted over 1178 to 1188, and waits of VectorE of 2.36 and 0.81 us at the first item. The same 0.66, and 2.36 and 0.80, are in e16, whose maxima take 2.9 us more than the 42.2 forecast. In e18 the clock is 0.83 there and these waits are 0.42 and 0.68; its maxima, with more values beside them, are no shorter (45.3). And behind the maxima, where the kernel before had 0.77 and 0.94, nothing was costed: 3.6 us against the kernel before, 2.2 against e8 with the same old turn. e12 shows that TensorE's pauses at the turn can cost this much (3.7 us); in the changed kernel itself filling them gave nothing (e14), as another pause followed. The rival half clock had the right kind of cause at much too large a size, and in part at another place.

So 3.6, 4.8, 2.9 and 3.6 are 14.9 of the missing 15.0 of the profiled execution. The 3.6 of the ring (e1: 4.3) and the 4.8 of the ones (e16) are shown by runs that change nothing else. The 2.9 and the 3.6 behind the maxima are argued from the rows of clock and waits. That the sum comes out so closely is partly luck, since untouched pieces scatter by 0.6 to 1.2 us each.

**The last attention (8.2 forecast, 2.9 measured).** The 21.1 us by steps were measured as 21.7: 3.13 for 3.3 at turn(0); 4.53 for 2.7 behind the sixth half block, whose two key items took 5.30 us for 3.44, with the clock at 0.50 over 1658 to 1661; 6.58 at the last landing for 5.0 and 1.2 of the table load behind it. The time of that landing had a slip: the terms from 42.9 on add up to 52.3 and not to the 50.3 written, and ScalarE's first ease came at 53.1. What was missing is the ring's term, 4.7. The negation: under 0.5 forecast, 0.20 measured. By the rule of the Trainium skill, SBUF — State Buffer, section "SBUF: two separate sides", the lock that held it is gone with the memset; the rows agree. GpSimd's subtraction, taken at 1.2 us because nothing would hold it up, took 1.16.

**Not in the sum at all:** fewer values early. I took 24 as given and found that values end the split part; e2 shows that eight of them cost less beside the maxima than ahead of them. And the start: 0.7 forecast, 1.0 measured (0.3 to 1.5 in the later runs). Nor is what e8 measured, 6.7 us for the rows of ones alone in the kernel before. By the medians 17 us of the forecast gain are missing, by the two profiled executions 22, and the steps above sum up the latter; how much of the 17 is the unexplained cost in e8 stays open.

The Trainium skill, TensorE: Matmul & The Clock Gate, section "A second HAM failure mode: psum-queue depth-cycling", stood in the prediction beside the half clock rival, since it says that short pauses between groups of matmuls can make the clock swing. Here e12 agrees with it: with pauses of 1.7 and 0.9 us the clock fell (e10), with both filled it stayed. In e14 it fell behind a pause of 1.36 us. How far it falls differs between executions with the same pauses (0.77 and 0.94 before, 0.79 and 0.76 in e8).

The range of 2210 to 2248 held the time, but the likeliest case did not, and 0.58 for it against 0.15 for slow landings was too sure of one landing time.

## What to carry to other kernels

A small ring behind a DMA store passes every late landing on: cost each store by what stands ahead of it in the queue, not by the landing of a lonely one, and put loads that nobody waits for yet (queries, constants) where no store stands behind them; the worst here went from one short row into three partitions. Where parts that are being stored have a space of their own, whoever needs the shared buffer next waits for them to be made and not to land. A table load is better placed ahead of such a wait, which no run tested by itself (with other parts, e10, the first group took 50.4 us, as untouched runs did). Where TensorE pauses at a turn, look at the granted clock behind it: pauses of 2.6 us together cost 3.7 here (e10 and e12), and idle matmuls that fill them paid where no further pause followed.

## What the runs showed of the hardware

- A DMA of 240 KB from one short row into three partitions held up the stores behind it more than stacks of 768 KB into 96 partitions did: with it ahead, a store of 3 x 128 KB landed 14 us after issue; without it there was no wait. In the thinnest stretches behind it 95 GB/s moved at a share of 1.01, and 70 at 1.54 when it was issued in more pieces (e19); without it 253 at 0.94 (e16). Whether its source or its few partitions do that stays open.
- The rows of ones and five stacks, 4.1 MB, issued in one go by GpSimd, took 20.1 us (median) to land the last transfer of a stack, and ScalarE waited 10.81 us for a store that SP had issued beside them (e5).
- Behind pauses of 1.7 and 0.9 us at the turn the granted clock was 0.61 over 5 us and 0.68 over the next 10 (e10); with 24 matmuls of about 3 us in these pauses it was 1.00, and the group behind them took 3.7 us less (e12).
- The time of one program goes with its mean granted clock: 102 executions of the kernel before span 2240.8 us (0.875) to 2265.0 (0.861).
